# Another order of work before and in the tile loop of the first attention, and one split moved from VectorE to GpSimd

### What does this kernel compute?

```python
def _L0_xattn_ref(q, k, v, igate_w, igate_b, fgate_w, fgate_b, out_w):   # q = layernorm(x), k = v = context
    gi = jnp.concatenate([q, k, v], axis=-1)
    ig = (gi @ igate_w.T + igate_b).transpose(0, 2, 1)
    fg = (gi @ fgate_w.T + fgate_b).transpose(0, 2, 1)
    ...
    log_f = jax.nn.log_sigmoid(fg)
    cs = jnp.cumsum(log_f, axis=-1)
    log_D = jnp.where(mask, cs[..., :, None] - cs[..., None, :], -jnp.inf) + ig[..., None, :]
    max_log_D = jnp.max(log_D, axis=-1, keepdims=True)
    D = jnp.exp(log_D - max_log_D)
    C = (jnp.einsum('bhsd,bhtd->bhst', qh, kh) / jnp.sqrt(jnp.float32(dh))) * D
    normalizer = jnp.maximum(jnp.abs(C.sum(-1, keepdims=True)), jnp.exp(-max_log_D))
    h = jnp.einsum('bhst,bhtd->bhsd', C / (normalizer + EPS), vh)
    hn = (h - h.mean(-1, keepdims=True)) / jnp.sqrt(var + LN_EPS)
    return (hn * out_w)...
x = x + jnp.tanh(g_xattn[0]) * _L0_xattn_ref(_layernorm(x), ctx, ctx, ...)
```

### What does the change do?

On VectorE the five parts that quantize the first weights move from between the links of the first chain to behind the last strip addition, `root(2)` moves ahead of `gates_out(0)`, and one `norm` stands between each two links. `value_mean(2)` moves into the loop at tile 2 and `value_mean(3)` to tile 4. The split of the second half's maximum moves from VectorE to GpSimd. The second weights are quantized at tiles 7 and 8 instead of 11, 14 and 19, and the first quarter's normalizers and head variance run one tile later. On TensorE the products with the context of groups 6 and 7 move ahead of the chain, and both last turns ahead of the last gates. On ScalarE the masks of the queries move behind the copies of the turned rows.

```diff
             split_g(1)
+            late_max, late_rest = m.gmax_parts[:, 1], m.g_t[:, 1, :]
+            pool.wait_ge(sm.gmax, 2)
+            rows_step.link(pool.tensor_copy(late_max[:, 0], m.gmax_t[:, 1, :]))
+            rows_step.link(pool.tensor_tensor(late_rest, m.gmax_t[:, 1, :], late_max[:, 0], ALU.subtract))
+            rows_step.link(pool.tensor_copy(late_max[:, 1], late_rest))
+            rows_step.link(pool.tensor_tensor(late_max[:, 2], late_rest, late_max[:, 1], ALU.subtract))
+            pool.sem_inc(sm.gmax_split, 1)
...
             statistics(3)
-            for part in range(3):
-                quantize_weights(part)
+            root(2)
             gates_out(0)
-            root(2)
+            norm(4)
             log_forget(0)
-            norm(4)
+            norm(5)
             log_gates(0)
             root(3)
             running_max(0)
             split_max(0)
-            norm(5)
             norm(6)
             norm(7)
             row_max(0)
-            for part in (3, 4):
-                quantize_weights(part)
...
-            value_mean(2)
+            for part in range(5):
+                quantize_weights(part)
...
-                if n == 2:
-                    value_mean(3)
+                if n in (2, 4):
+                    value_mean(2 + (n == 4))
...
-                if n == 6:
-                    split_max(1)
                 if n == 7:
                     row_max(1)
-                if n in (11, 14, 19):
-                    quantize_weights(5 + (11, 14, 19).index(n))
+                    quantize_weights(5)
+                if n == 8:
+                    quantize_weights(6)
+                    quantize_weights(7)
...
-                    if at == 1:
+                    late = k == 1
+                    if at == 1 + late:
                         normalizers(k - 1)
-                    if at == 2:
+                    if at == 2 + late:
                         head_squares(k - 1)
                         head_variance(k - 1)
...
             turn_gates(0)
+            gates_of_keys(6)
+            gates_of_keys(7)
+            turn(4)
             sum_forget(0)
-            turn(4)
+            turn(5)
             turn_order(0)
             turn_g(0)
             gates_of_rows(4)
             turn_max(0)
-            turn(5)
             gates_of_rows(5)
             turn(6)
-            for g in (6, 7):
-                gates_of_keys(g)
-                if g == 6:
-                    turn(7)
-                gates_of_rows(g)
+            turn(7)
+            gates_of_rows(6)
+            gates_of_rows(7)
             turn_gates(1)
...
             soft_plus(0)
-            masks_of(range(1, 3))
+            mask(1)
             rows_out_turned(4)
+            rows_out_turned(5)
...
-            masks_of(range(3, 5))
-            rows_out_turned(5)
-            masks_of(range(5, 7))
+            mask(2)
             rows_out_turned(6)
-            mask(7)
+            mask(3)
             rows_out_turned(7)
+            masks_of(range(4, 6))
             exp_max(0)
-            masks_of(range(8, 12))
+            masks_of(range(6, 12))
...
-                if k > 0 and at == 2:
+                if k > 0 and at == 2 + (k == 1):
                     head_root(k - 1)
```

### Where does the old version spend its time?

How to read it: one execution, slowest core, us unless ns; L and a number is a source line. 1 busy time by engine, 2 the same in 40 slices (tenths; PEclk the granted TensorE clock), 3 DMA queues, 4 the chain that set the end, 5 groups by cost and what they waited for, 6 DMA issues and landing times. The chain is left out here.

```text
span 299.1 us, 5694 instructions; the slowest of 8 cores (293.4 to 299.1 us)
## 1 busy us (share of the span) xinstructions
PE 219.5 (73%) x2020; PEld 139.8 (47%) x2020; DVE 217.6 (73%) x529; ACT 177.6 (59%) x353; POOL 104.6 (35%) x154
## 2 busy tenths in 40 slices
PE   0048468999989998001866428989999669999996
PEld 0012313555545555001322015368798447888875
DVE  5379996768999698984599977762662755886782
ACT  1536475578879968362897539446261128857640
POOL 7710027214437863625765300096800000013111
PEclk9998677999999999755697955885999577999999
DMA  4979120002000000002389525100000000700001
GB/s 120 268 202 313 24 54 5 2 2 56 0 2 2 3 1 2 0 0 70 24 263 302 43 56 79 22 2 0 2 2 4 0 1 4 282 0 1 2 0 35
DMA packets 28184, 16.85 MB, mean 56 GB/s; under 512 B 16572, under 2 KB 24612, under 8 KB 27876
## 3 DMA queue, kind: packets, MB, share of 16 engines
q1 hardware_dynamic: 26828, 15.97, 21.0%
q10 hardware_dynamic: 1328, 0.53, 0.7%
HBM read 15.62 MB, written 0.87 MB: 55 GB/s over the span
## 5 line engine op out<-in xcount | busy, mean ns | idle before, releaser
L699 PE MATMUL banks<-q_masked,context 64*64 64x256 f32 x256 | 34.4, 388 | 0.0
L1702 POOL TENSOR_TENSOR KT<-KT,stage_xt 128x512 f32<-128x512 f32 x6 | 7.8, 1293 | 70.1 <-DVE stage_xt L1731 70.1
L1780 ACT ACTIVATE W_raw<-banks,b_cols 128x512 f32<-128x512 f32 x32 | 21.1, 684 | 10.4 <-PE banks L1802 9.5
L845 ACT ACTIVATE decay<-banks 128x512 f32<-128x512 f32 x32 | 19.0, 596 | 11.1 <-PE banks L707 10.6
L489 DVE TENSOR_TENSOR c_t<-banks,decay 128x512 f32<-128x512 f32 x32 | 21.8, 686 | 4.0 <-ACT decay L845 2.3
L717 PE MATMUL banks<-values,c_t 128*64 128x34 f32 x512 | 21.1, 227 | 2.7 <-DVE c_t L489 2.6
L781 ACT ACTIVATE q_masked<-q_masked,q_mask 128x512 f32<-128x512 f32 x32 | 22.6, 726 | 0.0
L84 DVE BATCH_NORM_STATS2 row_stats<-X 128x6 f32<-128x128 f32 x72 | 15.4, 279 | 9.7 <-DMA X<-in_x_dram 5.7
L717 PEld LDWEIGHTS banks<-values,c_t 128*64 128x64 f32 x512 | 17.5, 137 | 9.9 <-DVE c_t L489 5.3
L1722 DVE TENSOR_TENSOR h_l<-W_raw,h_h 128x512 fp32r<-128x512 f32 x32 | 20.5, 682 | 0.0
L1127 ACT ACTIVATE silu<-banks,gu_scale 128x512 f32<-128x512 f32 (+1 forms) x24 | 15.9, 690 | 5.9 <-PE banks L1171 5.5
(11 more groups left out here) (346 smaller groups left out, 605.1 us busy)
## 6 DMA issues: line engine op xcount, KB each, us to landing
context<-in_ctx_t_dram SPq DMA_DIRECT2D x4, 512.0 KB, 13.2
C<-in_ctx_v_dram SPq DMA_DIRECT2D x4, 512.0 KB, 7.6
W_raw<-in_W_dram SPq DMA_DIRECT2D x1, 2048.0 KB, 12.3
C<-weight_dram SPq DMA_DIRECT2D x2, 1024.0 KB, 7.1
X<-in_x_dram SPq DMA_DIRECT2D x3, 512.0 KB, 11.1
pos_right<-pos_dram SPq DMA_DIRECT2D x12, 64.0 KB
X<-in_x_dram ACTq DMA_DIRECT2D x1, 512.0 KB, 16.2
CT<-in_ctx_t_dram SPq DMA_DIRECT2D x1, 256.0 KB, 3.9
```

The source lines that it names most:

```text
L699: ins = pe.matmul(out[half, :, c, :], context[half, tokens], m.q_masked[half, :, tokens], start=True, stop=True)
L845: act.activation(m.decay[n % len(m.decay)][:, :], banks[4 + n % 2], ACT.Exp).then_inc(sm.exped, 1)
L1780: act.activation(m.h[c][:, :], m.ps[UP[c]], ACT.Gelu, bias=m.b1_cols[:, 4 * e + c:4 * e + c + 1]).then_inc(sm.gelu, 1)
```

### What were the times without the change?

| what | value |
|---|---|
| time, median of 3 runs | 300.17 us (299.69 to 300.9) |
| profiled execution, its own time | 300.82 us |
| its span, slowest core (core 1) | 299.1 us (all cores 293.4 to 299.1) |
| mean granted TensorE clock, core 1 | 0.857 |
| busy, share of the span | PE 73%, DVE 73%, ACT 59%, POOL 35% |

### Faster or slower?

The kernel now needs 2.6% more time.

| what | before | after |
|---|---|---|
| time, median | 300.53 us (299.69 to 302.03) | 309.58 us (308.01 to 314.37) |
| ratio after/before | | 1.0265, 95% interval 1.0184 to 1.0345 |
| profiled execution, its own time | 300.82 us | 309.29 us |
| its span, slowest core | 299.1 us (core 1) | 307.6 us (core 5) |
| median of the eight cores: strip addition | 48.6 us | 42.3 us |

A ratio leaves out executions in which one die (four of the cores) was over 1% longer than the other at a lower clock, or which lay over 1.5% above the fastest; as single cores here fall to half clock by the kernel's own doing, the text also gives medians of all executions and of all cores' spans, and the argument goes by these.

A forecast was written before the change was run, and what follows sets the result against it. The prediction took TensorE, at clock 1.00, to bound the loop, so the gain was an earlier start: 6.3 us saved less 2.2 given back beside GpSimd, about 4.1. 300.2 - 4.1 = 296.1 us, between 293.6 and 298.9.

The forecast's parts named there:

- the change pays by starting the loop earlier: Before the tile loop of the first attention: 6.3 us less, 2.2 us given back, a gain of about 4.1 us.
- VectorE's waits of 2.21 and 0.97 us: Before the loop: waits for TensorE at the strip addition and for an exp before the first product; both should close.
- what the moved first quantization gives back beside GpSimd's subtractions: Ahead of the loop: three wide operations slowed beside GpSimd's value subtractions, estimated to give back 2.2 of the 6.3 us.
- In the loop value_mean and split_max only change places: nothing.: Inside the tile loop: moving value_mean and split_max was to change nothing in the time.
- TensorE at clock 1.00 stays the bound in the loop: Loop's first stretch: TensorE busy for all 18.10 us at granted clock 1.00, so hardly any gain inside the loop.
- The way to be slower: Ahead of and in the loop: 6.3 - 5.7 - 2 = -1.4, giving 301.6 us; chance of slower 0.05.
- the collision with GpSimd ahead of the loop: Ahead of the loop: each moved wide quantization operation waits for a whole GpSimd subtraction, 3 x 1.9 = 5.7 us.
- a direct stall of 2 us by the moved value means: Loop tiles 2 and 3: value_mean(2) with log_gates(1) stalls the full TensorE for 2 us more.

### Why was the prediction wrong?

The main cause of the slower time is the move of the last pieces of the second weight's quantization to tile 8 of the loop. There GpSimd was scaling sums and making values, 2 us per operation. Three VectorE operations that need 0.3 to 0.5 us each took 1.85 to 2.21 us, the product of the next tile came late, TensorE stood still for 4.42 us on every core, and every core then ran at half the granted clock for a while: six of the eight for 13.5 to 20.5 us, the slowest core for 20.5, two for about 3.5. With this weight's pieces alone moved in the old kernel it took 311.16 us (ratio 1.034); with them alone put back in the changed kernel, the median of the cores' spans fell from 304.5 to 295.7 us.

Point by point:

- **That the change pays by starting the loop earlier.** The loop did start earlier, and for the reason given: VectorE's waits of 2.21 and 0.97 us closed. The size was too large. The first product came 2.8 us earlier (median of the cores; 3.6 us between the slowest), not 4.1. The term that was too small is what the moved first quantization gives back beside GpSimd's subtractions: 2.2 us were set for three wide one-input operations. Measured on the slowest core: the scale of six columns took 0.43 instead of 0.17 us, the two-input multiplication 2.53 instead of 0.96, the first addition 2.17 instead of 0.56, together 3.4 us more. The two-input operation, half of that, wasn't counted at all. That an earlier start shortens the whole was not borne out as forecast; see what stays open below.
- **"In the loop value_mean and split_max only change places: nothing."** So the loop entered the sum at 0 us. This is the step that failed and turned the sign; the loop got 8.6 us longer (median of the cores). The diff also moved the second weight's pieces from tiles 11, 14 and 19 to 7 and 8, and the sum had no term for them, though the price of such an operation beside GpSimd (1.90 us) had just been read. The kernel before even shows the price: the first operation of the same piece 6, at tile 14, took 2.18 us beside an addition of GpSimd.

```profile
...
84.50 2.36 POOL L327 TENSOR_TENSOR X<-X,hsq 128x1024 f32<-128x1024 f32 x1 [6.13 <-DVE hsq L522]
...
84.88 2.18 DVE L384 TENSOR_SCALAR dn_raw<-dn_raw 128x352 f32<-128x352 f32 x1
...
```

- **That TensorE at clock 1.00 stays the bound in the loop.** Outside the stop it was the bound, but its clock was not a constant. With TensorE given products whose result nobody uses through the gap at tile 9, VectorE as late as before, all eight cores kept clock 1.00 behind it, and the five cores that had not fallen ahead of the loop had one of 64.8 us, against 70.5 us (median) in the changed kernel, 61.9 before it, and 62.5 for an untouched core with the pieces put back. So VectorE's lateness itself costs 2 to 3 us of loop and the clock behind the stop most of the rest.
- **The way to be slower.** It set 301.6 us, from the collision with GpSimd ahead of the loop (5.7 us) and a direct stall of 2 us by the moved value means. The collision that set the time was another, at tile 8, and the sum had no half clock in it.

A second cause stood behind the first. The first weights' quantization between the strips and the loop lets TensorE stop there too. In the four profiled executions that have this stop, it is 3.4 us on nine cores, and all nine fell to half clock behind it, for 3.5 to 20.5 us; where it was 1.7 to 1.8 us, two of 17 fell. With the second weight's pieces put back, 8 of 80 core spans still lay above 302 us (the two of the profiled execution with this stop and half clock for 17.0 and 20.5 us), and since the slowest core is the time, the median was still 304.57 us. Both quantizations put back left none of 80 (300.92 us); the second weight's put back and ten unused products in that gap left 2 of 80 (299.39 us).

That VectorE's operations wait for GpSimd was tested by cutting GpSimd's two jobs at tile 8 to an eighth, with VectorE's program unchanged: the three operations took 0.32 to 0.46 us and TensorE did not stop at tile 9. It is the meeting with GpSimd, not VectorE's load. The Trainium skill, "SBUF — State Buffer", section "Who interferes with whom", says that VectorE and GpSimd share one pair of ports, which whoever comes first holds for a whole instruction while the other is blocked; it names VectorE operations in a two-port mode, and those with two SBUF inputs against a GpSimd operation that reads SBUF. The trace agrees in the times: each late operation ended within 0.2 us of a GpSimd operation's end. It also fits that the product of scores (in PSUM) and decay kept its 0.69 us, beside wide GpSimd operations too.

On the clock, the Trainium skill, "TensorE: Matmul & The Clock Gate", section "HAM oscillation — how this bites in real kernels", describes a TensorE that waits between bursts and starts the next one at the lower clock. The trace of the slowest core agrees: a stop of 4.42 us, then a granted clock of 0.50.

What stays open: where an earlier loop start goes. With the second weight's pieces put back and the gap ahead of the loop filled, the cores' median was 295.55 us, just that of the old kernel run beside it (the kernels ran in two groups, and the old one in both), though in the profiled executions the first product came 3 us earlier. The loop gave back 1.0 us of it (62.9 against 61.9 us). The other 2 us are a gain in the profiled execution, which was the fastest of its ten, and not in the median of all; no run shows why. With the pieces put back and the gap not filled it was 295.7 against 297.0 us in the same group, 1.3 us of gain for the typical core. With both quantizations back, TensorE waited 3.28 us for the strips, and the slowest core did the first scores at half clock, 3.68 us instead of 1.94. That accounts for the late first product of that core; the cores' median of 297.1 us, against 295.55 in its group, is not explained by it. Open is also why the same stop is followed by half clock for 3.5 us on one core and for 20.5 us on another.

### What carries over to other kernels?

Before moving a VectorE operation that is free where it stands, list what GpSimd runs beside the new place, and charge each wide SBUF operation with a whole GpSimd operation (2 us here against 0.3). Then ask whether the engine that bounds the stage will stand still: a stop of 4.4 us on TensorE cost a direct 2 to 3 us here and 1.5 to 8 us more in half clock, by the core. With eight cores it is enough that one falls: 8 of 80 core spans above 302 us were spread over six of ten executions. An edit that moves several small things needs a term for each in the sum.

### What did the runs show of the hardware?

- The fall is not equally long on every core. With the same program and the same gap of 4.42 us at tile 9, six cores were at half clock for 13.5 to 20.5 us and two for about 3.5; in the loop's length it is 66.3 us against 72.7.
- Ahead of the loop, all nine cores with a stop of 3.4 us fell, and two of 17 with one of 1.7 to 1.8 us.
- The clock did not come back at once under full load: core 5 had TensorE busy for 8.00 of 8 us in two stretches at 0.50 and was at 0.76 in the third.
- 4.6 us of products whose result nobody uses, in the place of the gap at tile 9, were enough to keep the clock at 1.00 there on all eight cores.
- A two-input SBUF operation of VectorE (128x768) suffered beside GpSimd as one-input ones did: 2.53 us instead of 0.96.
